# A new order of steps for an attention and feed-forward block, with one dummy matmul and two bias spreads moved to ScalarE

### Which function is being tuned?

```python
x = x + attn(layernorm(x))        # x: 4 x 1024 x 128, 16 heads of 8
x = x + ffn(layernorm(x))
# attn
qkv = x @ c_attn_w.T + c_attn_b
q_lat = rope(q @ q2l_w.T + q2l_b); k_lat = rope(k @ kv2l_w.T + kv2l_b)   # latent size 32
v_lat = v @ kv2l_w.T + kv2l_b
att = softmax(causal((q_lat @ wqk_w.T + wqk_b) @ k_lat.T * 32 ** -0.5))
y = (att @ v_lat) @ l2o_w.T + l2o_b
return y @ cproj_w.T + cproj_b
# ffn: three products with weights of +1 and -1, 256 -> 512 -> 512 -> 128
h = s0 * (concat(x, -x) @ pm(k0)); h = relu(h) * 2
h = s1 * (h @ pm(k1)); h = relu(h) * 2
return s2 * (h @ pm(k2))
```

### Which lines change?

Three things change. The list of steps has another order; among other things the `J` steps come in the order `k:1 k:0 q:1 q:0` and before `L:0:k0`, `F:0` comes before the first `S` step, the `S`, `V` and `E` steps are spread otherwise among the `B` steps, and the `B` steps of the later groups start earlier. A new step `H:0` makes one product on a warm-up tile that nothing reads. The two operations that spread a bias over 128 columns go from VectorE to ScalarE.

```diff
 ORDER = """
-    C T:0 T:1 N L:0:q0:0 L:0:k0:0 J:q:1 J:q:0 L:0:k1:0 L:0:k1:1 L:0:q0:1 J:k:0 J:k:1 L:0:q1:0 L:0:k0:1 Q:0:0 L:0:q1:1 W:0:0 K:0:1 K:0:0
-    U:0 B:0:0:0 B:0:0:1 B:0:0:2 B:0:0:3 B:0:0:4 B:0:0:5 B:0:0:6 W:0:1 B:0:0:7 L:1:q:0 Q:0:1 L:1:q:1 L:1:k0:0 B:0:1:0 U:1 L:1:k1:0
-    L:1:k0:1 L:1:k1:1 B:0:1:1 L:2:q:0 L:2:k0:0 B:0:1:2 B:0:1:3 W:1:0 B:0:1:4 L:2:q:1 M:0:0 L:2:k1:0 B:0:1:5 L:2:k0:1 B:0:1:6 B:0:1:7
-    L:2:k1:1 K:1:1 K:1:0 B:0:1:8 B:0:1:9 B:0:1:10 B:0:1:11 L:3:q:0 L:3:q:1 B:0:1:12 B:0:1:13 B:0:1:14 B:0:1:15 B:1:1:0 B:1:1:1 B:1:1:2
-    S:0:0:0 R:0 B:1:1:3 S:0:0:1 B:1:1:4 W:2:0 Q:1:0 F:0 Q:2:0 M:0:1 S:0:1:0 S:0:1:1 B:1:1:5 B:1:1:6 B:1:1:7 V:0:0 V:0:1 Y:0 S:1:0:0
...
+    C T:0 T:1 N L:0:q0:0 L:0:q0:1 L:0:k1:0 J:k:1 J:k:0 L:0:k1:1 J:q:1 J:q:0 L:0:k0:0 L:0:k0:1 L:0:q1:0 K:0:0 W:0:0 U:0 Q:0:0
+    B:0:0:0 B:0:0:1 B:0:0:2 L:0:q1:1 B:0:0:3 B:0:0:4 B:0:0:5 L:1:k1:0 B:0:0:6 L:1:q:0 K:0:1 B:0:0:7 L:1:q:1 L:1:k1:1
+    L:1:k0:0 H:0 W:0:1 Q:0:1 L:2:q:0 B:0:1:0 M:0:0 L:1:k0:1 L:2:k0:0 L:2:q:1 B:0:1:1 B:0:1:2 B:0:1:3 L:2:k1:0 U:1 G K:1:1
+    B:0:1:4 L:2:k1:1 B:0:1:5 L:2:k0:1 B:0:1:6 W:1:0 B:0:1:7 B:0:1:8 B:0:1:9 L:3:q:0 B:0:1:10 K:1:0 L:3:q:1 Q:1:0 B:0:1:11
+    F:0 B:0:1:12 B:1:1:0 B:0:1:13 S:0:0:0 B:0:1:14 B:1:1:1 S:0:0:1 B:0:1:15 R:0 S:0:1:0 B:1:1:2 B:1:1:3 W:2:0 S:0:1:1 M:0:1
...
 """
...
+                if what == "H":
+                    warm_up(1)
+                elif what == "C":
...
+                elif what == "F" and step[1] == 1:
+
+                    act.wait_ge(ident_in, DMA)
+                    act.wait_ge(by_kept, 1)
+                    nc.scalar.activation(b_y_wide[:, :], ident[:, :], ACT.Identity, bias=b_y[:, 0:1], scale=0.0).then_inc(by_kept, 1)
+                    nc.scalar.activation(b_v_wide[:, :], ident[:, :], ACT.Identity, bias=b_qkv[:, 2:3], scale=0.0).then_inc(by_kept, 1)
...
                     nc.vector.tensor_tensor(b_y[:, :], job[:, 0:1], b_l2o[:, :], ALU.add).then_inc(by_kept, 1)
-                    dve.wait_ge(by_kept, 1)
-                    nc.vector.tensor_scalar(b_y_wide[:, :], ident[:, :], 0.0, b_y[:, 0:1], ALU.mult, ALU.add).then_inc(by_kept, 1)
-                    nc.vector.tensor_scalar(b_v_wide[:, :], ident[:, :], 0.0, b_qkv[:, 2:3], ALU.mult, ALU.add).then_inc(by_kept, 1)
```

More of the change, by code:

```diff
@@ L109 @@
-    S:0:0:0 R:0 B:1:1:3 S:0:0:1 B:1:1:4 W:2:0 Q:1:0 F:0 Q:2:0 M:0:1 S:0:1:0 S:0:1:1 B:1:1:5 B:1:1:6 B:1:1:7 V:0:0 V:0:1 Y:0 S:1:0:0
-    K:2:1 B:1:1:8 B:1:1:9 B:1:1:10 S:1:0:1 B:1:1:11 S:1:1:0 K:2:0 B:1:1:12 B:1:1:13 B:1:1:14 S:1:1:1 B:1:1:15 L:3:k0:0 R:1 B:2:1:0
-    S:1:2:0 S:1:2:1 B:2:1:1 B:2:1:2 B:2:1:3 V:1:0 V:1:1 F:1 M:1:1 B:2:1:4 S:1:3:0 B:2:1:5 S:1:3:1 W:3:0 L:3:k0:1 V:1:2 V:1:3 F:2
-    L:3:k1:0 Q:3:0 L:3:k1:1 B:2:1:6 S:2:0:0 B:2:1:7 S:2:0:1 B:2:1:8 B:2:1:9 B:2:1:10 S:2:1:0 S:2:1:1 K:3:0 Y:1 B:2:1:11 B:2:1:12
@@ L113 @@
[L113 to L116, removed]
@@ L117 @@
-    B:3:0:2 S:5:0:0 S:5:0:1 V:4:2 V:4:3 Y:4 M:2:0 S:5:1:0 S:5:1:1 E:3 E:4 S:6:0:0 S:6:0:1 B:3:0:3 V:5:0 V:5:1 Y:5 M:3:0 X:1:turn_y
-    S:6:1:0 S:6:1:1 X:1:project E:5 S:7:0:0 S:7:0:1 V:6:0 V:6:1 Y:6 S:7:1:0 S:7:1:1 X:1:turn_xn E:6 V:7:0 V:7:1 Y:7 E:7 X:1:layer0
-    X:0:turn_y X:0:project X:1:layer1 X:1:layer1_end X:0:turn_xn X:1:layer2 X:0:layer0 X:0:layer1 X:0:layer1_end X:0:layer2
+    C T:0 T:1 N L:0:q0:0 L:0:q0:1 L:0:k1:0 J:k:1 J:k:0 L:0:k1:1 J:q:1 J:q:0 L:0:k0:0 L:0:k0:1 L:0:q1:0 K:0:0 W:0:0 U:0 Q:0:0
@@ new lines @@
+    B:0:0:0 B:0:0:1 B:0:0:2 L:0:q1:1 B:0:0:3 B:0:0:4 B:0:0:5 L:1:k1:0 B:0:0:6 L:1:q:0 K:0:1 B:0:0:7 L:1:q:1 L:1:k1:1
+    L:1:k0:0 H:0 W:0:1 Q:0:1 L:2:q:0 B:0:1:0 M:0:0 L:1:k0:1 L:2:k0:0 L:2:q:1 B:0:1:1 B:0:1:2 B:0:1:3 L:2:k1:0 U:1 G K:1:1
+    B:0:1:4 L:2:k1:1 B:0:1:5 L:2:k0:1 B:0:1:6 W:1:0 B:0:1:7 B:0:1:8 B:0:1:9 L:3:q:0 B:0:1:10 K:1:0 L:3:q:1 Q:1:0 B:0:1:11
+    F:0 B:0:1:12 B:1:1:0 B:0:1:13 S:0:0:0 B:0:1:14 B:1:1:1 S:0:0:1 B:0:1:15 R:0 S:0:1:0 B:1:1:2 B:1:1:3 W:2:0 S:0:1:1 M:0:1
+    Q:2:0 F:1 B:1:1:4 B:1:1:5 L:3:k1:0 V:0:0 K:2:1 B:1:1:6 V:0:1 B:1:1:7 B:1:1:8 S:1:0:0 K:2:0 B:1:1:9 B:1:1:10 S:1:0:1
@@ new lines @@
+    B:1:1:11 B:1:1:12 S:1:1:0 B:2:1:0 Y:0 B:1:1:13 B:2:1:1 S:1:1:1 B:2:1:2 S:1:2:0 B:1:1:14 B:1:1:15 V:1:0 L:3:k1:1 R:1 E:0
+    Q:3:0 W:3:0 L:3:k0:0 B:2:1:3 S:1:2:1 V:1:1 M:1:1 B:2:1:4 S:1:3:0 B:2:1:5 S:1:3:1 L:3:k0:1 V:1:2 V:1:3 P K:3:1 B:2:1:6
+    B:2:1:7 B:2:1:8 S:2:0:0 S:2:0:1 F:2 B:2:1:9 B:2:1:10 S:2:1:0 Y:1 B:2:1:11 K:3:0 B:2:1:12 B:2:1:13 S:2:1:1 S:2:2:0
+    B:3:1:0 B:2:1:14 B:2:1:15 V:2:0 B:3:1:1 S:2:2:1 R:2 B:3:1:2 B:3:1:3 V:2:1 B:3:1:4 S:2:3:0 B:3:1:5 S:2:3:1 M:2:1 V:2:2
+    V:2:3 B:3:1:6 B:3:1:7 Y:2 B:3:1:8 S:3:0:0 S:3:0:1 B:3:1:9 F:3 S:3:1:0 B:3:1:10 B:1:0:0 B:3:1:11 S:3:1:1 S:3:2:0 B:3:1:12
@@ new lines @@
+    B:3:1:13 S:3:2:1 B:1:0:1 B:3:1:14 S:3:3:0 B:3:1:15 S:3:3:1 V:3:0 R:3 V:3:1 E:1 E:2 M:3:1 V:3:2 V:3:3 S:4:0:0 Y:3 B:2:0:0
+    S:4:0:1 B:2:0:1 B:1:0:2 S:4:1:0 B:2:0:2 B:1:0:3 S:4:1:1 B:2:0:3 B:3:0:0 S:4:2:0 V:4:0 E:3 M:2:0 M:1:0 S:4:2:1 S:4:3:0
+    V:4:1 S:4:3:1 B:3:0:1 B:3:0:2 S:5:0:0 S:5:0:1 V:4:2 Y:4 V:4:3 S:5:1:0 B:3:0:3 S:5:1:1 E:4 S:6:0:0 S:6:0:1 M:3:0
+    X:1:turn_y V:5:0 V:5:1 Y:5 S:6:1:0 S:6:1:1 E:5 X:1:project S:7:0:0 S:7:0:1 Y:6 V:6:0 V:6:1 S:7:1:0 S:7:1:1 E:6
+    X:1:turn_xn Y:7 V:7:0 V:7:1 E:7 X:1:layer0 X:0:turn_y X:0:project X:1:layer1 X:1:layer1_end X:0:turn_xn X:1:layer2
@@ L120 @@
+    X:0:layer0 X:0:layer1 X:0:layer1_end X:0:layer2
 """
@@ L470, in _ @@
                     job = bank[JOB_BANK[step]]
-                if what == "C":
+                if what == "H":
+                    warm_up(1)
+                elif what == "C":
                     pe.wait_ge(first_in, DMA)
```

### Where does the old version spend its time?

One profiled execution on the slowest core, in us unless ns is written; L12 is line 12 of the kernel. 1 busy time (PEld: TensorE's weight loads), 2 busy tenths in 40 slices (PEclk: granted clock), 3 DMA queues, 4 the chain that ended last, 5 costly groups with the idle time before them and its releaser, 6 DMA issues.

```text
span 132.1 us, 4034 instructions; the slowest of 8 cores (128.7 to 132.1 us)
## 1 busy us (share of the span) xinstructions
PE 123.3 (93%) x1702; PEld 81.5 (62%) x1702; DVE 82.9 (63%) x182; ACT 72.7 (55%) x121; POOL 60.0 (45%) x64
## 2 busy tenths in 40 slices
PE   6999997999999999999999798999999999789891
PEld 2446654362224678766578476867768787579780
DVE  0562678957799737986488769957743423465521
ACT  0413765146772535993789738635868769422320
POOL 8440499979999998370398930005000002011000
PEclk9999998656885569999999999999999999999999
DMA  4896006988100000000000000000000000000101
GB/s 114 164 303 202 2 0 90 233 243 293 42 0 2 5 0 2 5 0 5 0 5 0 5 0 5 0 5 0 5 0 5 5 5 0 2 5 0 40 0 40
DMA packets 3793, 6.05 MB, mean 46 GB/s; under 512 B 416, under 2 KB 2336, under 8 KB 3776
## 3 DMA queue, kind: packets, MB, share of 16 engines
q1 hardware_dynamic: 3008, 4.72, 12.9%
q10 hardware_dynamic: 768, 1.08, 3.0%
HBM read 4.37 MB, written 0.26 MB: 35 GB/s over the span
## 4 chain that ended last, share of the span: by engine, by line
PE 81%; DVE 10%; ACT 5%; issue 2%; ACTq 0%; DVEq 0%
PE psum L573 13%; PE psum L595 12%; PE psum L540 10%; PE psum L673 5%; PE psum L450 5%; PE psum L506 5%; PE psum L579 4%; PE psum L513 4%; DVE row_max L895 3%; DVE part_max L895 3%; ACT probs L769 3%; PE psum L696 3%; PE psum L502 3%; PE psum L543 3%; PE psum L527 2%
## 5 line engine op out<-in xcount | busy, mean ns | idle before, releaser
L769 ACT ACTIVATE probs<-psum 128x896 f32<-128x896 f32 (+2 forms) x48 | 36.8, 810 | 15.7 <-PE psum L579 12.6
L895 DVE TENSOR_REDUCE row_max<-psum 128x1 bf16<-128x512 f32 (+2 forms) x52 | 30.5, 645 | 6.3 <-PE psum L543 6.3
L540 PE MATMUL psum<-k_hi,q_hi 32*128 32x512 f16 (+1 forms) x96 | 28.1, 374 | 1.6 <-DVE row_max L895 0.6
L895 DVE TENSOR_REDUCE part_max<-psum 128x1 bf16<-128x512 f32 x32 | 20.8, 688 | 7.1 <-PE psum L540 7.0
L573 PE MATMUL psum<-q_hi,k_hi 32*128 32x256 f16 (+1 forms) x192 | 24.3, 250 | 0.6 <-ACT probs L769 0.5
L573 PE MATMUL psum<-q_lo,k_hi 32*128 32x256 f16 (+1 forms) x192 | 24.1, 247 | 0.0
L573 PE MATMUL psum<-q_hi,k_lo 32*128 32x256 f16 (+1 forms) x192 | 23.9, 247 | 0.0
L579 PE MATMUL psum<-shift,pack_masks 32*128 32x64 bf16 (+3 forms) x288 | 23.7, 219 | 0.0
L595 PE MATMUL psum<-probs,vg 128*32 128x256 f32 (+3 forms) x384 | 18.1, 329 | 0.0
L540 PEld LDWEIGHTS psum<-k_hi,q_hi 32*128 32x128 f16 x96 | 8.0, 93 | 13.6 <-DVE row_max L895 6.9
L579 PEld LDWEIGHTS psum<-shift,pack_masks 32*128 32x128 bf16 x288 | 14.7, 96 | 0.7
(11 more groups left out here) (125 smaller groups left out, 214.0 us busy)
## 6 DMA issues: line engine op xcount, KB each, us to landing
in_parts<-qk_parts SPq DMA_DIRECT2D x6, 192.0 KB, 4.2
cos_sin<-in_cos_sin SPq DMA_DIRECT2D x2, 512.0 KB, 10.0
pack_out<-in_out_w SPq DMA_DIRECT2D x1, 642.5 KB, 6.9
row_max<-in_row_max SPq DMA_DIRECT2D x4, 128.0 KB, 4.3
pack_proj<-in_proj ACTq DMA_DIRECT2D x1, 449.5 KB, 10.1
pack_bits<-in_bits SPq DMA_DIRECT2D x1, 448.0 KB, 7.5
x_keys<-in_x_keys ACTq DMA_DIRECT2D x2, 128.0 KB, 4.6
x_keys<-in_x_keys SPq DMA_DIRECT2D x2, 128.0 KB, 3.7
```

Source lines behind the costliest of these rows:

```text
L540: last = nc.tensor.matmul(job[:, place:place + w], rows(q_hi[g], h, slice(i * P, (i + 1) * P)), rows(k_hi[g], h, slice(k0, k0 + w)), start ...
L769: nc.scalar.activation(probs[duo % RING][:, 2 * hp:2 * hp + 2, 0:w], psum[:, S_BANKS[hp][0]:S_BANKS[hp][1] + 1, 0:w], ACT.Exp, scale=SCALE ...
L895: nc.vector.tensor_reduce(to, source, AX.X, ALU.max).then_inc(max_taken, 1)
```

### How fast was the old version?

| what | before |
|---|---|
| time, median of 3 runs | 134.01 us (133.82 to 134.22) |
| span of the profiled execution's slowest core (core 1) | 132.1 us |
| spans of the eight cores | 128.7 to 132.1 us |
| TensorE busy (core 1) | 123.3 us, 93% |
| VectorE busy | 82.9 us, 63% |
| ScalarE busy | 72.7 us, 55% |
| GpSimd busy | 60.0 us, 45% |
| mean granted TensorE clock, core 1 | 0.924 |
| share of TensorE in the chain that ended last | 81% |

### What was expected?

The prediction took TensorE, busy 93% of the span, as the bound, with gains only from its clock. Its sum was 134.0 - 1.3 - 0.5 + 0.3 - 0.1 + 0.2 = 132.6 us, range 129.8 to 135.0 us.

### Did it help?

Change in run time: +2.2%.

The changed kernel takes 136.70 us (median of 4 runs, 135.89 to 137.45) beside 134.00 us for the kernel before (133.82 to 134.22). The ratio is 1.0215, with a 95% interval of 1.0157 to 1.0274: it is slower by about 2%.

The account below looks back on a forecast made before the run.

Parts of the forecast that it names:

- That the clock is what the change acts on: TensorE, busy 93% of the span, keeps all its products, so any gain must come from its clock, low between 20 and 50 us.
- the term of 1.3 us for a second dip: Clock dip of some 9 us at half speed: wide products among narrow ones shorten it, worth about 1.3 us.
- The first dip, 0.5 us of gain on the slow cores: Earlier clock dip, 24 to 28 us on core 1: about 1 us less at half speed on slow cores, worth 0.5 us.
- The rival that the prediction named: Narrow score products still cause dips in the same places, spread exponentials add waits: about 134.9 us; chance of slower 0.25.
- The dummy product was priced at 0.3 us: The added warm-up product on TensorE costs at most its 0.46 us; 0.3 us was taken as loss.
- new waits at 0.2 us: Later half, where TensorE is nearly free of idle time: another order can hardly gain, 0.2 us of loss taken.
- the 0.1 us allowed for moving them: Bias spreads moved to ScalarE free 0.56 us of VectorE, but TensorE is the limit: 0.1 us of gain taken.

### Why was the prediction wrong?

The prediction was 132.6 us with a range of 129.8 to 135.0 us; the kernel took 136.7 us, against 134.0 us before.

**The main cause.** The changed kernel's TensorE clock falls on fewer cores, but a core that falls near 40 us stays at 0.50 (1.2 GHz) for 20 to 24 us, where before every core stayed for 7 to 10 us. Each execution had one to four such cores out of eight, by their mean clocks of 0.91 to 0.92, and the slowest sets the time. In the profiled execution core 3 loses 12.0 us of full-speed work in that way and ends at 135.0 us, while cores that don't fall end at 123.8 to 125.1 us. Two runs that add wide products and change nothing else bear it out. With six dummy products of 128 rows, in three pairs, behind the wide product that stands at about 42 us, no core stayed down, the slowest ended at 126.8 us and the kernel took 128.67 us (0.960 of the kernel before, beside 1.0215 for the change). The one core seen to fall there near 40 us was back after 3 us; that only one of eight fell, where four had, the six products don't explain, as they stand behind the place of the fall. With eleven of them set in the stretch of 32-row products in front of it no core fell there at all, and the kernel took 132.58 us, in executions with another and earlier loss of clock. The order alone, without its dummy product and with the bias spreads on VectorE, took 136.88 us (four executions at 136.8 to 137.1 us, one at 134.3 us).

**That the clock is what the change acts on: right.** TensorE was busy at 93 to 94% in both kernels, and 2.0 of the 2.9 us by which the slowest span grew are lost clock. The Trainium skill, in "TensorE: Matmul & The Clock Gate", section "Part 1: The HAM clock gate", says that a hardware monitor holds the array at 1.2 GHz or lets it run at 2.4 GHz by how busy it has been; the two levels are those of this trace. Its advice there, to avoid idle gaps between bursts of matmuls, is not what holds the clock down here: core 3 was busy for 4.00 of 4.00 us in each stretch from 44 to 64 us and got 0.50 in all of them. Most of its products there use 32 of the 128 rows or, in the products with the values, 32 of the 128 columns, and with more wide ones set among them no core stayed down.

**The step that failed: the term of 1.3 us for a second dip that becomes "a quarter to a third" shorter.** The second dip is the fall of the clock near 40 us. On the slowest core it cost 5.2 us of full-speed work before and 12.0 us after, so a gain of 1.3 us was forecast and the core lost 6.8 us. The prediction went by the wide products that come to stand among the narrow ones, and took the folding step `F:0`, put early, for a help. It left out what stood where the dip ended before: `F:0` right behind the wide step `W:2:0`, on core 1 a stretch of 3.8 us of wide products without a break from 45.2 to 48.9 us, and all eight cores came back with this pair or within 2 us of its end. The new order took that pair apart, and the next long block without 32-row products on core 3 is at 59.7 to 64.8 us. With `F:0` alone moved early in the old order the kernel took 136.11 us (1.009 of before), some cores didn't fall and others stayed for 13 to 14 us. But the pair is not the whole of it: with the two put together again in the new order six cores of eight came back after it and two stayed down to 64 us, and the kernel took 137.96 us. Two cores that had both fallen at 36.7 us and met the pair 0.7 us apart went different ways. So that the stays are long is measured, and why they are long in this order stays in part open.

**The first dip, 0.5 us of gain on the slow cores: ten times that came, and it is not shown to be the order's doing.** Between 20 and 38 us the slowest core lost 5.0 us of full-speed work before and nothing after. Before, five of the eight cores fell to 0.50 between 25 and 32 us, and all had 0.81 from about 21 us on; in the changed kernel one core fell there, for 3 us, and none had 0.81. But the run with eleven dummy products has the same steps as the changed kernel up to about 36 us, and in its trace all eight cores had 0.81 and three fell to 0.50 before 32 us. So the early loss differs between executions of the same steps. In the two profiled executions its absence hides most of the 6.8 us that the longer stay costs the slowest core; how much of it belongs to the order stays open.

**A mean in place of the worst core.** The sum took a shorter dip on all cores alike. What came was a split, 11 us wide in the profiled execution, and the time is the maximum over eight cores. With 10 of the 32 cores of the four executions down, an execution without one would be rare, (22 / 32) to the power of 8 or one in twenty if cores fell independently of each other (an estimate), and none was seen. The rival that the prediction named, falls in the same places and a time of 134.9 us, had the direction, but it too had no longer stay in it.

**The small terms.** The dummy product was priced at 0.3 us and new waits at 0.2 us. The spans don't show either: with the lost clock taken off, the cores lie between 121.6 and 124.6 us before and between 120.5 and 125.1 us after. The two bias spreads cost ScalarE 0.40 and 0.39 us. Left on VectorE in the new order they took 1.21 and 1.30 us, not the 0.28 us each of the old order, and on one core TensorE waited 1.8 us for the row maximum behind them. Whether the 0.1 us allowed for moving them was too little the time doesn't show (136.88 us for the order alone, 136.70 us with the dummy product and the spreads moved).

### What carries over to other kernels?

A clock that falls has two ends, and they are moved by different things: look in the trace for what the array did before it fell, and separately for what it did before it came back, and be wary of taking such a block apart when reordering: one step moved away from it cost the old order 1%. Count the cores, not only the mean: where the slowest of eight is the time, a change that spares seven cores and lengthens the stay of one is a loss; one of the four executions was just that, at 137.45 us. Compare the early stretches of two traces before crediting a change with them: with the same steps up to 36 us, cores lost up to 3.9 us there in one execution and nothing in another. With six wide dummy products in three pairs behind the narrow stretch, cores without a fall ended 1 to 2 us later and the kernel was 8 us quicker; thirteen of them spread singly among narrow products cost the old order 7.6 us (141.76 against 134.17): a core that had fallen stayed down for 17 us.

### What was not expected of the hardware?

- TensorE at 0.50 with no idle time at all: 20 us on end, 4.00 busy of 4.00 in each stretch, in the changed kernel, with products of 32 rows and of 32 columns. In the old order with thirteen dummies, narrow and wide products by turns from 41 to 51 us did not end it either.
- The same program at the same step goes either way. Cores 6 and 7 of one execution fell at 36.7 us, met 3.8 us of wide products at 41.6 and 42.3 us, and returned at 64 and at 47 us. What tells them apart was not tested.
- A third level, 0.81, stood on all cores of a trace from about 21 us on, for 4 to 16 us, and in other traces on none; the kernel before had it, the changed one not. The Trainium skill, in the same section, tells of a limit of 13/16 of the clock (81.2%) once three cores of a die run dense matmuls; the level agrees, and the order of steps doesn't decide it: the run with eleven dummy products had it on all eight cores, with the same steps as the changed kernel up to 36 us. All four traces taken on one chip had it on six cores or more, the two taken on another chip on none. What decides it stays open.
- A 128x128 fp32 operation of VectorE with a scalar took 0.28 us while GpSimd had nothing to do and 1.21 and 1.30 us while GpSimd was at its rope products. The Trainium skill, "GPSIMD Engine Reference", section "1. Specifications", says that the two engines share their interfaces to the on-chip memory and hinder each other in some modes of VectorE; these durations agree with that.
